# Attention keys in blocks of 500 columns in place of 400, with rows shared between two blocks, and item chunks loaded and freed by halves

**Profile.** How to read it: one execution, slowest core, us unless ns; L and a number is a source line. 1 busy time by engine, 2 the same in 40 slices (tenths; PEclk the granted TensorE clock), 3 DMA queues, 4 the chain that set the end, 5 groups by cost and what they waited for, 6 DMA issues and landing times.

```text
span 412.0 us, 6263 instructions; the slowest of 8 cores (409.5 to 412.0 us)
## 1 busy us (share of the span) xinstructions
PE 380.9 (92%) x2020; PEld 318.9 (77%) x2020; DVE 279.4 (68%) x842; ACT 240.6 (58%) x581; POOL 88.4 (21%) x104
## 2 busy tenths in 40 slices
PE   0999999999999999999999999999999999999910
PEld 0999797997997979979979799799799993333310
DVE  1278777787787786886877868869979987222150
ACT  3377575675775766856757668667666762122240
POOL 3073120021122122211222213223423310000000
PEclk9999999999999999999999999999999999999985
DMA  7999699999733632337346364465394569999758
GB/s 181 328 339 264 191 289 327 324 297 317 254 127 121 213 124 49 115 130 215 109 138 200 127 219 129 142 199 164 100 257 164 167 196 297 328 348 347 252 138 173
DMA packets 20609, 86.48 MB, mean 210 GB/s; under 512 B 5824, under 2 KB 8032, under 8 KB 14176
## 3 DMA queue, kind: packets, MB, share of 16 engines
q1 hardware_dynamic: 17088, 81.54, 63.1%
q0 software_dynamic: 2384, 3.23, 3.1%
q10 hardware_dynamic: 1104, 1.31, 1.4%
HBM read 81.26 MB, written 4.81 MB: 209 GB/s over the span
## 4 chain that ended last, share of the span: by engine, by line
PE 84%; DMA 9%; ACT 2%; DVE 1%; issue 0%; ACTq 0%; SPq 0%
PE k_ps L650 69%; PE logit_ps L679 13%; DMA items<-items_l 7%; DMA ue_raw<-ue_l 2%; PE score_ps L662 1%; PE logit_ps L689 1%; ACT logits L474 1%; DVE x L526 1%; ACT logits L465 0%; ACTq L476 0%; ACT x_hi L375 0%; DVE logits L606 0%; ACT ue_hi L427 0%; DVE neg_max L518 0%; ACT attn L400 0%
## 5 line engine op out<-in xcount | busy, mean ns | idle before, releaser
L650 PE MATMUL k_ps<-x_hi,ue_hi 128*128 128x400 f32 x512 | 178.2, 348 | 10.5 <-ACT x_hi L375 10.5
L650 PE MATMUL k_ps<-x_lo,ue_hi 128*128 128x400 f32 x512 | 177.5, 347 | 0.0
L650 PE MATMUL k_ps<-x_hi,ue_lo 128*128 128x400 f32 x512 | 177.3, 346 | 0.0
L412 ACT ACTIVATE th<-k_ps,q_t 128x200 f32<-128x200 f32 x256 | 92.8, 422 | 63.4 <-PE k_ps L650 62.7
L650 PEld LDWEIGHTS k_ps<-x_hi,ue_hi 128*128 128x128 f32 x512 | 96.7, 189 | 18.8 <-ACT ue_hi L427 10.5
L509 DVE SCALAR_TENSOR_TENSOR weighted<-th,ve,weighted 128x400 f32<-128x400 f32 x96 | 61.8, 644 | 57.7 <-ACT weighted L421 42.6
L650 PEld LDWEIGHTS k_ps<-x_hi,ue_lo 128*128 128x128 f32 x512 | 97.4, 190 | 0.0
L650 PEld LDWEIGHTS k_ps<-x_lo,ue_hi 128*128 128x128 f32 x512 | 96.8, 189 | 0.0
L335 POOL DMA_INDIRECT mask_bias<-masked_const,where x50 | 51.1, 1022 | 186.5 <-DMA mask_bias<-masked_const,where 182.0
L679 PE MATMUL logit_ps<-items,cat 128*64 128x512 f32 (+1 forms) x416 | 87.2, 570 | 1.0 <-DMA items<-items_l 0.5
L526 DVE CUSTOM_DVE_ANT_0 x<-x,attn 128x200 f32<-128x200 f32 x256 | 81.5, 373 | 0.8 <-ACT attn L400 0.6
(11 more groups left out here) (62 smaller groups left out, 151.9 us busy)
## 6 DMA issues: line engine op xcount, KB each, us to landing
items<-items_l SPq DMA_DIRECT2D x48, 1024.0 KB, 12.5
x<-x_l SPq DMA_DIRECT2D x31, 800.0 KB, 5.5
probs_out<-logits SPq DMA_DIRECT2D x8, 256.0 KB, 8.2
mask_bias<-logits POOLq DMA_DIRECT2D x1, 1562.5 KB, 16.1
mask_now<-mask_bias POOLq DMA_DIRECT2D x12, 128.0 KB, 3.1
we_raw<-we_l SPq DMA_DIRECT2D x1, 1024.0 KB, 11.4
probs_out<-logits ACTq DMA_DIRECT2D x4, 256.0 KB, 7.4
items<-items_end SPq DMA_DIRECT2D x4, 212.0 KB, 16.6
```

The costliest lines, as they stand in the source:

```text
L412: made = nc.scalar.activation(th[:, m, cols], k_ps[:, m, cols], ACT.Tanh, bias=q_t[:, m, row:row + 1])
L650: made = nc.tensor.matmul(k_ps[:, m, 0:COLS], weights[:, k, w], moving[:, k], start=(k == 0 and n == 0), stop=(k == KT - 1 and n == 2))
```

**Starting point.**

| | before |
|---|---|
| median of 3 runs | 417.04 us (415.98 to 417.39) |
| span of the profiled execution | 412.0 us, the slowest of 8 cores (409.5 to 412.0) |
| PE busy | 380.9 us, 92% |
| PEld busy (weight loads) | 318.9 us, 77% |
| DVE busy | 279.4 us, 68% |
| ACT busy | 240.6 us, 58% |
| DMA mean | 210 GB/s |
| chain that ended last, PE | 84%, of it the keys 69% |
| chain that ended last, DMA | 9%, of it the items 7% |

**Reference program.**

```python
q = last_memory @ We.T                                   # (512, 512)
k = einsum('bsh,ih->bsi', all_memory, Ue)                # 512 rows x 200 positions x 512
score = einsum('bsh,h->bs', tanh(q[:, None, :] + k), Ve[0])
attn = softmax(score, axis=1)                            # over the 200 positions of a row
ctx = einsum('bs,bsh->bh', attn, all_memory)
cat = concatenate([ctx, last_memory], axis=1)            # 512 x 1024
logits = cat @ item_matrix_transpose                     # 1024 x 12500
logits = logits.at[rows, mask].set(-1e9)                 # 50 masked items in each row
return softmax(logits, axis=1)
```

**Change tried.**

- Keys are made in 24 blocks of 500 columns (two rows and a half) and two closing blocks of 400 columns. The column total stays 12,800.
- A row that falls on two blocks is two softmax segments with a maximum, a sum and a pooled context each. Twelve rows are shared. In the last block the segments are scaled to the joint maximum and added.
- The tanh result has two buffers, where each of the four output tiles had one.
- The ring holds five item chunks in place of six. A chunk is two half buffers, each loaded and freed by itself, and eight half buffers in place of three whole ones are laid over the memory of the attention.
- Tanh, exponential and pooling run for each segment, so a 500-column block has three where a block had two; the maximum of a half row is an instruction of its own.

```diff
-STEP_ROWS = 2
 X_SLOTS = 4
 SIDES = 2
 WIDTH = 512
-RING = 6
+RING = 5
 FILLERS = 2
-def attention_rank(nc, x_l, last_l, we_l, ue_l, ve_l, items_l, items_end, hist, out):
-    STEPS, _, KT, COLS = x_l.shape
-    S = COLS // STEP_ROWS
+HALVES = 2
+WIDE = 5
+NARROW = 4
+NARROW_BLOCKS = 2
+UNIT = 2048
+def blocks_of(rows):
+    wide = (rows * HALVES - NARROW_BLOCKS * NARROW) // WIDE
+    counts = [WIDE] * wide + [NARROW] * NARROW_BLOCKS
+    assert sum(counts) == rows * HALVES and wide % 2 == 0
+    return counts
...
+    segments = []
+    at = 0
+    for count in counts:
+        held, h = [], at
+        while h < at + count:
+            whole = h % HALVES == 0 and h + 1 < at + count
+            held.append((h // HALVES, (h - at) * PART, S if whole else PART, None if whole else h % HALVES))
+            h += HALVES if whole else 1
+        segments.append(held)
+        at += count
+    segments_before = [sum(len(held) for held in segments[:t]) for t in range(STEPS + 1)]
+    shared = [row for held in segments for row, _, _, half in held if half == 0]
+    SHARED = len(shared)
+    shared_rows = slice(shared[0], shared[-1] + 1, shared[1] - shared[0])
+    assert shared == list(range(B))[shared_rows]
+    maxima = [1 + any(half is not None for *_, half in held) for held in segments]
+    maxima_before = [sum(maxima[:t]) for t in range(STEPS + 1)]
+    MOST_ROWS = segments[WIDES][0][0]
...
-    slot_of = [n % RING for n in range(EARLY + RING)]
-    cycle = [RING, RING + 1, RING + 2] + [(EARLY + i) % RING for i in range(RING)]
-    slot_of += [cycle[i % len(cycle)] for i in range(len(order) - len(slot_of))]
-    before = [max((m for m in range(n) if slot_of[m] == slot_of[n]), default=None) for n in range(len(order))]
+    PARTS = 2
+    RING_UNITS = RING * PARTS
+    TAIL_X2, TAIL_X3, TAIL_HI0, TAIL_LO0, TAIL_HI1, TAIL_LO1, TAIL_UE_HI, TAIL_UE_LO = range(RING_UNITS, RING_UNITS + 8)
+    tail_units = [TAIL_X2, TAIL_X3, TAIL_HI0, TAIL_LO0, TAIL_HI1, TAIL_LO1, TAIL_UE_HI, TAIL_UE_LO]
+    by_ring = PARTS * (EARLY + RING)
+    unit_of = [h % RING_UNITS for h in range(by_ring)] + tail_units
+    unit_of += [(by_ring + i) % RING_UNITS for i in range(RING_UNITS)] + tail_units
+    unit_of = unit_of[:PARTS * len(order)]
+    assert len(unit_of) == PARTS * len(order)
+    before = [max((g for g in range(h) if unit_of[g] == unit_of[h]), default=None) for h in range(len(unit_of))]
...
-        th = sb("th", [P, KT, COLS], F32)
+        units_at = {}
+        def unit(name, dt, tail):
+            units_at[tail] = -(-nc.sbuf_base // 32) * 32
+            return sb(name, [P, UNIT], dt)
+        x_hi, x_lo = [None] * 2, [None] * 2
+        assert KT * COLS <= UNIT and KT * H == UNIT and STEPS % 2 == 0 and (STEPS - NARROW_BLOCKS) % X_SLOTS == 0
+        ue_hi_flat = unit("ue_hi", F32R, TAIL_UE_HI)
+        ue_lo_flat = unit("ue_lo", F32R, TAIL_UE_LO)
+        ue_hi = ue_hi_flat[:].rearrange("p (k h) -> p k h", k=KT)
+        ue_lo = ue_lo_flat[:].rearrange("p (k h) -> p k h", k=KT)
+        x_hi[0] = unit("x_hi0", F32R, TAIL_HI0)
+        x_lo[0] = unit("x_lo0", F32R, TAIL_LO0)
+        x_hi[1] = unit("x_hi1", F32R, TAIL_HI1)
+        x_lo[1] = unit("x_lo1", F32R, TAIL_LO1)
+        x = [unit("x0", F32, "x0"), unit("x1", F32, "x1"), unit("x2", F32, TAIL_X2), unit("x3", F32, TAIL_X3)]
+        th = sb("th", [P, 2, COLS], F32)
...
+        shared_ctx = sb("shared_ctx", [P, HALVES, KT, SHARED], F32)
...
-                    sp.wait_ge(ctx_made, (t - X_SLOTS + 1) * STEP_ROWS)
-                sp.dma_start(x[t % X_SLOTS][:], x_l[t]).then_inc(x_loaded[t % X_SLOTS], 16)
-            def load_items(n):
-                half, c = order[n]
-                slot, w = slot_of[n], widths[c]
-                if before[n] is not None:
-                    sp.wait_ge(products_made, before[n] + 1)
-                elif slot == RING:
+                    sp.wait_ge(ctx_made, segments_before[t - X_SLOTS + 1])
+                sp.dma_start(tiles_of(x[t % X_SLOTS], t), source_of(t)).then_inc(x_loaded[t % X_SLOTS], 16)
+            def load_part(h):
+                half, c = order[h // PARTS]
+                r, w = unit_of[h], widths[c]
+                if before[h] is not None:
+                    sp.wait_ge(parts_used, before[h] + 1)
+                elif r == TAIL_X2:
+                    sp.wait_ge(ctx_made, segments_before[STEPS - NARROW_BLOCKS - 1])
+                elif r == TAIL_X3:
+                    sp.wait_ge(ctx_made, segments_before[STEPS - NARROW_BLOCKS])
+                elif r in (TAIL_HI0, TAIL_LO0):
                     sp.wait_ge(keys_made, (STEPS - 1) * KT)
-                    sp.wait_ge(ctx_made, (STEPS - X_SLOTS + 2) * STEP_ROWS)
-                elif slot > RING:
+                elif r in (TAIL_HI1, TAIL_LO1, TAIL_UE_HI, TAIL_UE_LO):
                     sp.wait_ge(keys_made, STEPS * KT)
-                elif slot == RING - 1:
-                    sp.wait_ge(q_made, KT)
+                elif r == UE_RAW_UNIT:
+                    sp.wait_ge(ue_lo_made, KT)
+                elif r == STEPS_UNIT:
                     sp.wait_ge(where_step, WHERE_STEPS)
                     sp.wait_ge(sides_step, SIDE_STEPS)
-                elif slot == RING - 2:
-                    sp.wait_ge(ue_lo_made, KT)
+                elif r == WE_RAW_UNIT:
+                    sp.wait_ge(q_made, KT)
                 source = items_l[half, c] if c < FULL else items_end[half]
-                for part in range(2):
-                    k = slice(part * KT // 2, (part + 1) * KT // 2)
-                    sp.dma_start(items[slot][:, k, :, 0:w], source[:, k]).then_inc(item_loaded[slot][part], 16)
+                k = slice(h % PARTS * KT // PARTS, (h % PARTS + 1) * KT // PARTS)
+                sp.dma_start(items[r][:, 0:KT // PARTS * SIDES * w],
+                             source[:, k].rearrange("p k s w -> p (k s w)")).then_inc(item_loaded[r], 16)
+            def load_items(n):
+                for part in range(PARTS):
+                    load_part(n * PARTS + part)
...
             def attention(t):
-                act.wait_ge(neg_max_made, t + 1)
+                act.wait_ge(neg_max_made, maxima_before[t + 1])
                 if t >= 1:
-                    act.wait_ge(ctx_made, t * STEP_ROWS)
-                for g in range(STEP_ROWS):
-                    cols = slice(g * S, (g + 1) * S)
-                    row = t * STEP_ROWS + g
-                    nc.scalar.activation(attn[:, cols], score_ps[:, t % 2, cols], ACT.Exp,
-                                         bias=neg_max[:, t % 2, g:g + 1],
-                                         accum_out=denom[:, row:row + 1]).then_inc(attn_made, 1)
+                    act.wait_ge(ctx_made, segments_before[t])
+                whole = 0
+                for row, first, count, half in segments[t]:
+                    cols = slice(first, first + count)
+                    if half is None:
+                        bias, total = neg_max[:, t % 2, whole:whole + 1], denom[:, row:row + 1]
+                        whole += 1
+                    else:
+                        j = shared.index(row)
+                        bias, total = shared_neg_max[:, half, j:j + 1], shared_denom[:, half, j:j + 1]
+                    nc.scalar.activation(attn[:, cols], score_ps[:, t % 2, cols], ACT.Exp, bias=bias,
+                                         accum_out=total).then_inc(attn_made, 1)
             def tanh(t, m):
                 act.wait_ge(keys_made, t * KT + m + 1)
-                if t >= 1 and m > 0:
-                    act.wait_ge(weighted_made, (t - 1) * (KT - 1) + m)
-                for g in range(STEP_ROWS):
-                    cols = slice(g * S, (g + 1) * S)
-                    row = t * STEP_ROWS + g
-                    made = nc.scalar.activation(th[:, m, cols], k_ps[:, m, cols], ACT.Tanh,
+                if m == 2:
+                    act.wait_ge(weighed_first, t + 1)
+                elif m == 3:
+                    act.wait_ge(weighted_made, t * (KT - 1) + 1)
+                elif t >= 1:
+                    act.wait_ge(weighted_made, (t - 1) * (KT - 1) + m + 2)
+                for row, first, count, half in segments[t]:
+                    cols = slice(first, first + count)
+                    made = nc.scalar.activation(th[:, m % 2, cols], k_ps[:, m, cols], ACT.Tanh,
                                                 bias=q_t[:, m, row:row + 1])
...
             def maximum(t):
                 dve.wait_ge(scores_made, t + 1)
-                s = score_ps[:, t % 2, 0:COLS].rearrange("p (g s) -> p g s", g=STEP_ROWS)
                 if t >= 2:
-                    dve.wait_ge(attn_made, (t - 1) * STEP_ROWS)
+                    dve.wait_ge(attn_made, segments_before[t - 1])
+                whole = [first for _, first, _, half in segments[t] if half is None]
+                s = score_ps[:, t % 2, whole[0]:whole[0] + len(whole) * S].rearrange("p (g s) -> p g s", s=S)
```

(133 more changed lines are left out.)

74 lines of the change are left out of this document (46 added, 28 removed).

**Outcome.** Run time went up by 0.71%.

| | before | after |
|---|---|---|
| median | 416.7 us (4 runs, 415.98 to 417.39) | 419.88 us (4 runs, 419.52 to 420.54) |
| ratio to before | | 1.0071, 95% interval 1.0052 to 1.0090 |
| spans of the cores, profiled execution | 409.5 to 412.0 us | 410.9 to 418.0 us |

What follows compares the result with a forecast made beforehand. TensorE was taken to bound the kernel through the keys: 4.5 us less there (up to 10), 0.5 us more at the start, tail unchanged, some gain perhaps lost to waits. Predicted 412.6 us, range 407.5 to 416.8.

Steps and rivals of the forecast that it cites:

- the 15.4 ns: Key matmuls on TensorE: time beyond streaming 400 columns, taken as fixed per instruction; keys 4.5 us less, up to 10.
- The weight load: Key matmuls on TensorE: 114 ns per load, as in the queries, fits behind 166.7 ns of column streaming.
- The first x block: Kernel start: a quarter larger, loaded and split before the first matmul, estimated to cost 0.5 us.
- The tail keeps its length: After the last key block: seven full chunks and the small one remain; four half buffers freed early offset the smaller ring.
- VectorE has little room: Key blocks without an item product: some of the gain may turn into TensorE waits; no separate size given.
- The strongest way to the other side: Key blocks: VectorE outlasts TensorE's 10.9 us, waits of half a microsecond a block, 425 us; slower overall had 0.11.

**Why the prediction was wrong.**

The forecast was 412.6 us, 4 us faster. The kernel took 419.88 us against 416.7 before. The change gained 0.7 us of TensorE's key matmuls and lost about 4 us elsewhere.

**The main cause of the loss** is that it holds less of the items ahead. Wider key blocks take memory, and the ring of item buffers gave it: 10 half buffers in place of 12, with only one early free buffer to make up. With the key blocks put back to 400 columns and that ring kept, the kernel still took 1.0036 of the time before; with one more half buffer of 1 MB beside it, 0.9978. That MB is worth 0.58%, 2.4 us. The wide kernel with a longer ring was not run. There the same shows by leaving out 2 MB of the tail's loads: with mask adds of one column it took 1.0072 with them and 1.0019 without. It acts through the tail: from about 5 us before the keys' end to the last product, items stream in at some 330 GB/s. From that rate I estimate that a missing MB costs some 3.2 us until TensorE binds; 2.4 were measured. In the changed kernel the products ended 52.1 to 55.6 us after the keys, before 49.8 to 51.3; with 2 MB less to load, 49.8 to 51.4.

**The second cause** is the wider block itself: a later start, and waits in the last blocks that hide behind the items. Blocks of 400 columns with the same short ring took 1.0036, the wide ones 1.0071. With mask adds of one column the waits were gone and the time stayed at 1.0072. With 2 MB less to load it was 1.0048, and 1.0019 with both. The losses therefore do not add up; each shows when the other is away.

Step by step:

- *At full clock 400 columns should stream in 166.7 ns; the 15.4 ns that a matmul takes beyond that belong to the instruction; 288 matmuls fewer save 4.5 us, up to 10.* Wrong, and the step on which the sign hung: this term of the sum measured 0.7 us. A matmul took 182.1 ns at 400 columns and 226.9 ns at 500: 0.448 ns a column and 2.9 ns fixed, at a granted clock of 1.00. The two widths leave nearly all of the 15.4 ns to the columns, and a single pace at one width could not tell. A third width, one of the three products on 300 columns, gave 138.9 ns over whole blocks, between the 140.4 of a fixed 15.4 ns and the 137.3 of the two widths. Why the three lie on no single line is open. The Trainium skill, page "TensorE: Matmul & The Clock Gate", section "Back-to-back issue gap", gives N/2.4 + 2.5 ns for an isolated warm gap, an estimate of 169.2 and 210.8 ns for the two widths. This trace does not agree in the pace, with 182.1 and 226.9. The formula's fixed part is near the 2.9 ns here, and by it 288 instructions fewer are worth 0.7 us.
- *The weight load, 114 ns each in the queries, is hidden behind the columns.* Nothing speaks against it: the pace went with the columns.
- *The first x block, a quarter larger, costs 0.5 us at the start.* Under-sized: the first slice of the weights landed at 11.1 us in place of 9.1, and the first key matmul began at 11.6 to 13.7 us in place of 9.5 to 10.6. With 400-column blocks it was back at 9.3 to 11.0 us.
- *The tail keeps its length, since seven full chunks and the small one are left after the last block either way.* Wrong. The count was right: both kernels had issued 36 half-chunk loads when the keys ended. But three of the four half buffers said to come free before that were issued together, only 4.6 to 5.5 us ahead of it (7.1 on core 7), and 3 MB take over 9 us at 330 GB/s. The count by the moment of release was taken for one by the moment of landing.
- *VectorE has little room where no product fills the block, so some of the gain may turn into waits.* The mechanism was right, and its place was the end: the last four blocks of the slowest core ran 4.3 us over TensorE's work, and no wait on this scale stood in between. Some 2.8 us of it are waits. The other 1.5 us are a cost that the prediction did not have: after a wait of 1.9 us the granted clock fell from full to half, and twelve matmuls took 3.73 us in place of 2.18. Not named was what pushes VectorE over: GpSimd's mask adds hold its instructions for 0.8 to 0.9 us each. The kernel before has such holds too, two of them between 305 and 329 us on core 3, and no wait of TensorE beside them. With adds of one column the keys ended at 340.1 to 341.7 us on all cores in place of 341.3 to 346.4.
- *The strongest way to the other side was VectorE outlasting TensorE by half a microsecond in every block, 425 us.* The waits came at the end alone. It fits that up to there a product of 3.58 us, in which VectorE can catch up, stands in every second block.

Two things stay open. One is why the kernel with the item products one block later took 1.0105. The other is why the rest after the last product was 2.4 us shorter in the profiled execution. The chain up to the end of the last ScalarE instruction took 7.8 us in both kernels, so the difference lies in writing out the results, 12.8 us before and 10.4 after. Before, all eight cores reached that point within 2.2 us, after, within 6.4; whether cores that write together slow each other was not tested.

**What to carry to other kernels.**

Before paying memory for wider matmuls, get the pace at two widths: the time beyond the ideal of one width does not say whether it goes by the instruction or by the column. When buffers are traded, follow the transfer that binds at the end and count what has landed when it begins to bind, not what has been released. Where two waits lie side by side, taking one away may change nothing; take both away before calling either harmless. And look at the granted clock behind a wait: the wait may be paid a second time there.

**What the runs showed of the hardware.**

- Key matmuls with 4-byte operands and 128x128 weights took 182.1 ns at 400 and 226.9 ns at 500 columns at the full granted clock. That is 0.448 ns for each further column, 7.5% above 1/2.4 GHz; between 300 and 400 columns it was 0.431 ns. The closing products of 512 columns, with 128x64 weights, start in pairs, one for each side, and a pair takes 430 ns.
- Behind a wait of 1.9 us the granted clock of TensorE fell from 2.4 to 1.2 GHz, on one core each of two executions. Twelve 400-column matmuls took 3.73 us there in place of 2.18. A wait of 2.6 us on another core left the granted clock at 1.00.
- A VectorE instruction beside a GpSimd add of 128x512 took 1.54 us in place of 0.74, or 1.53 in place of 0.67. The Trainium skill, page "SBUF — State Buffer", section "Who interferes with whom", says that a VectorE instruction with two SBUF inputs contends with a GpSimd instruction that reads SBUF. The trace agrees: both kinds of VectorE instruction have two such inputs, and with adds of one column none of the kind took over 1.0 us in the last blocks of the two cores looked at.
- A 25% larger first block of x (1000 KB in place of 800) went with a 256 KB load on another queue landing 2.0 us later, at 11.09 us in place of 9.05. With 800 KB again, and blocks of 400 columns, it landed at 8.8 us.
